# A decoder layer on one core: window products issued earlier over three tiles, sums moved, the group loop written out, and the query product in three rounded passes

**Profiler page.** The page is one execution under the profiler, slowest core; times in us unless marked ns, Lnnn a source line. Parts: engine busy times, 40 slices in busy tenths (PEclk is TensorE's granted clock), DMA queues, the critical chain, the costliest instruction groups (busy, mean ns, idle before and its releaser), DMA issues. The chain is left out here.

```text
span 1413.5 us, 23308 instructions
## 1 busy us (share of the span) xinstructions
PE 1223.1 (87%) x8032; PEld 1003.3 (71%) x8032; DVE 854.1 (60%) x1501; ACT 597.0 (42%) x987; POOL 652.9 (46%) x541
## 2 busy tenths in 40 slices
PE   5999798877897887888788699993699999999996
PEld 3655566666665665656656577772699999999996
DVE  3777336665435576344576334333788888888883
ACT  1343423433413343322334244441466666666662
POOL 5446127556216666114846422222345555555552
PEclk9999899998999899899899899996799999999998
DMA  7433201112011021110120321101656766666660
GB/s 183 126 117 108 56 19 41 24 19 70 16 26 31 13 39 33 42 31 11 39 33 19 121 41 41 32 19 22 213 188 232 238 231 233 225 219 221 206 199 5
DMA packets 95395, 133.59 MB, mean 95 GB/s; under 512 B 42394, under 2 KB 76908, under 8 KB 89411
## 3 DMA queue, kind: packets, MB, share of 16 engines
q1 hardware_dynamic: 79299, 111.30, 26.1%
q0 software_dynamic: 16000, 21.07, 5.5%
HBM read 113.04 MB, written 24.73 MB: 97 GB/s over the span
## 5 line engine op out<-in xcount | busy, mean ns | idle before, releaser
L1736 PE MATMUL psH<-xhigh,whigh 128*128 128x256 f32 x736 | 209.3, 284 | 7.9 <-DVE wlow L1584 6.5
L1736 PE MATMUL psH<-xlow,whigh 128*128 128x256 f32 x736 | 206.9, 281 | 0.0
L1736 PE MATMUL psH<-xhigh,wlow 128*128 128x256 f32 x736 | 206.9, 281 | 0.0
L450 POOL TENSOR_TENSOR ve<-mv,eps 128x2 f32<-128x2 f32 x32 | 6.2, 193 | 348.8 <-DVE mv L908 175.0
L1258 PE MATMUL psD<-vo,pT 128*128 128x128 f32 x1024 | 139.7, 285 | 31.2 <-DVE o L892 31.0
L1584 DVE TENSOR_TENSOR wlow<-staged,whigh 128x2048 fp32r<-128x2048 f32 x69 | 158.5, 2298 | 0.0
L1258 PEld LDWEIGHTS psD<-vo,pT 128*128 128x128 f32 x1024 | 130.2, 200 | 39.5 <-DVE o L892 24.6
L1736 PEld LDWEIGHTS psH<-xhigh,whigh 128*128 128x128 f32 x736 | 141.2, 192 | 8.6 <-issue 6.8
L1653 ACT ACTIVATE whigh<-staged 128x2048 fp32r<-128x2048 f32 x69 | 132.3, 1919 | 28.1 <-PEq L147 16.3
L1736 PEld LDWEIGHTS psH<-xlow,whigh 128*128 128x128 f32 x736 | 140.2, 190 | 0.0
L1736 PEld LDWEIGHTS psH<-xhigh,wlow 128*128 128x128 f32 x736 | 140.0, 190 | 0.0
(11 more groups left out here) (208 smaller groups left out, 2723.2 us busy)
## 6 DMA issues: line engine op xcount, KB each, us to landing
staged<-in_L_ffn_w SPq DMA_DIRECT2D x69, 1024.0 KB, 5.1
tokens<-out_rows POOLq DMA_DIRECT2D x32, 256.0 KB, 7.8
kT<-k_cols SPq DMA_DIRECT2D x16, 308.0 KB, 8.0
vo<-v_rows SPq DMA_DIRECT2D x16, 308.0 KB
xb<-in_x SPq DMA_DIRECT2D x32, 128.0 KB
b2s<-in_L_ffn_b SPq DMA_DIRECT2D x23, 128.0 KB
k_cols<-qT SPq DMA_DIRECT2D x4, 616.0 KB
v_rows<-pT SPq DMA_DIRECT2D x4, 616.0 KB
```

Source lines behind the costliest of these rows:

```text
L1736: ins = mm(psH[:, q % 2 * PAIR + c, part, :], lhs, rhs, start=i == 0, stop=i == len(passes) - 1)
```

**Timings so far.**

| | before |
|---|---|
| median of 3 runs | 1413.79 us (1408.73 to 1415.9) |
| profiled execution | 1415.32 us, span 1413.5 us |
| PE (TensorE) busy | 1223.1 us, 87% |
| DVE (VectorE) busy | 854.1 us, 60% |
| POOL (GpSimd) busy | 652.9 us, 46% |
| ACT (ScalarE) busy | 597.0 us, 42% |
| granted TensorE clock, mean | 0.946 of full speed |

**Task.**

```python
# local attention: windows of 8, 16 heads of 16, shift 4
q, k, v = split(roll(layernorm(x)) @ w_qkv + b_qkv)
attn = softmax(q @ k.T * 16 ** -0.5 + bias)
x = x + roll_back(attn @ v @ w_proj + b_proj)
# cross attention: 16 heads of 64
q = layernorm(x) @ Wq            # 256 -> 1024, the query product
x = x + softmax(q @ (context @ Wk).T * SCALE) @ (context @ Wv) @ Wo + bo
# experts: top-1 of 8
x = x + where(top1 == i, (a * sigmoid(g)) @ w2[i] + b2[i], 0)
```

**Patch.**

1. Local products go over three tiles instead of two (`tmp1` and the two tiles of `wk` and `wv`, which are free after the prologue), so GpSimd may be one more product ahead of the sums. `xw` no longer takes products after the first group, so the next windows are loaded and their statistics taken a turn earlier.
2. The q and k columns of all window pairs are computed ahead of the v columns, and GpSimd starts its products after those 8 items instead of all 12, within sequence 0 of the turn.
3. VectorE's sums stand at other places, many of them between sequence start, logits and maxima; choosing the expert comes behind all four maxima. The window exponential goes between query copies.
4. On TensorE the logits come ahead of the transposes for the query product.
5. The query product takes `wq_high x_high + wq_low x_high + wq_high x_low` (float32r) instead of one float32 product. ScalarE rounds, VectorE subtracts, also once for the weights in the prologue.
6. The hardware loop over turns 1 and 2 is written out.

```diff
-QKV_PARTS = {v: [(k // 3, k % 3) for k in ks] for v, ks in
-             {2: [0], 3: [1, 2], 4: [3, 4], 5: [5, 6], 6: [7, 8], 7: [9, 10, 11]}.items()}
+QKV_ORDER = [(pair, part) for pair in range(WS // 2) for part in range(2)] + [(pair, 2) for pair in range(WS // 2)]
+QKV_SCORES = 8
+QKV_PARTS = {v: [QKV_ORDER[k] for k in ks] for v, ks in
+             {1: [0], 2: [1, 2], 3: [3], 4: [4, 5], 5: [6, 7], 6: [8, 9], 7: [10, 11]}.items()}
...
-        products = [xw, tmp1]
+        first_products = [xw[:], tmp1[:]]
+        products = [tmp1[:], wk[:]..., wv[:]...]
+        def product_of_item(n, i):
+            return first_products[i % 2] if n == 0 else products[(n * TMP_ITEMS + i) % 3]
...
-            eng.wait_ge(consumed, item + 1)
+            eng.wait_ge(consumed, item + 1 if n == 0 else item)
...
 GpSimd, per sequence b of a turn
-   b 0: scores_of(0, 1) after norm2, on wd_done of all 12 items
-   b 1: scores_of(2), (3, 4, 5), (6, 7)   b 2: values_of(0, 1), (2, 3)   b 3: values_of(4), (5, 6, 7)
+   b 0: scores_of(0, 1, 2) on wd_done of 8 items, norm2, scores_of(3, 4, 5)
+   b 1: scores_of(6, 7)   b 2: values_of(0, 1), norm2, values_of(2, 3, 4, 5)   b 3: values_of(6, 7)
...
 ScalarE
+            def queries_rounded(j, b):
+                ps, value = full("XN2'", j, b)
+                then(act, nc.scalar.activation(x_high[:].rearrange("p k n -> p (k n)"), ps, copy), x_rounded, j + 2)
+                nc.scalar.activation(act_idle[:], ident[:, 0:1], copy).then_inc(a_done, 1)
...
+                if i == 1:
+                    act.wait_ge(weights, 16 * N_WEIGHTS)
+                    nc.scalar.activation(wq_high[:], wq, copy).then_inc(wq_rounded, 1)
...
 VectorE
+            def split_queries(j, b):
+                item, bank = A("XN2'", j, b)
+                dve.wait_ge(x_rounded, j + 2)
+                then(dve, nc.vector.tensor_tensor(x_low[:].rearrange("p k n -> p (k n)"), psA[:, bank, :],
+                                                  x_high[:].bitcast(F32).rearrange("p k n -> p (k n)"), ALU.subtract),
+                     x_split, j + 2)
...
-   b 1: sums 0-5 among head outputs   b 2: 6, 7 ahead, then scale, shift, divide, values 0, 1   b 3: values 2-7
+   b 0: score sums 0, 1 about start_sequence, 2 behind the logits, 3 behind maxima(0)
+   b 1: sums 4, 5 ahead, 6 among the head outputs, 7 behind start_sequence, scale, split_queries, shift
+   b 2: divide ahead, value sums 0, 1 among the head outputs, 2 behind the logits, 3 behind maxima(0)
+   b 3: value sums 4, 5 ahead, 6, 7 among the head outputs
                     if not last:
                         maxima(0, j, b)
                         maxima(1, j, b)
+                        maxima(2, j, b)
+                        maxima(3, j, b)
                     if not first:
                         choose(j - 1)
-                    if not last:
-                        maxima(2, j, b)
-                        maxima(3, j, b)
...
 TensorE
-                    for c in range(KC):
-                        ins = mm(ps[:, u * N:(u + 1) * N], wq[:, c, (2 * q + u) * P:(2 * q + u + 1) * P],
-                                 xT[:, c, :], start=c == 0, stop=c == KC - 1)
+                    cols = slice((2 * q + u) * P, (2 * q + u + 1) * P)
+                    passes = [(w[:, c, cols], x[:, c, :]) for w, x in
+                              ((wq_high, x_high), (wq_low, x_high), (wq_high, x_low)) for c in range(KC)]
+                    for i, (w, x) in enumerate(passes):
+                        if q == 0 and u == 0 and i == 2 * KC:
+                            pe.wait_ge(x_split, j + 2)
+                        ins = mm(ps[:, u * N:(u + 1) * N], w, x, start=i == 0, stop=i == len(passes) - 1)
...
-                    if not last:
-                        turn_normed(xn, "XN2'", j, b, normed2, j + 2)
                     if first:
...
                         logits("LOG", j, b, last)
                     if not last:
+                        turn_normed(xn, "XN2'", j, b, normed2, j + 2)
                         queries(0, j, b)
...
-            with pe.Fori(1, NG - 1) as g:
+            for g in range(1, NG - 1):
                 turn(g, True)
```

More of the change, by code:

```diff
@@ L82, in __init__ @@
     def __init__(self, eng, sem):
[L83 to L93, removed]
+        self.eng, self.sem, self.n = eng, sem, 0
     def done(self, ins):
@@ L98, in done @@
         self.n += 1
-        self.eng.wait_ge(self.sem, self.turn * self.per_turn + (self.before + self.n))
+        self.eng.wait_ge(self.sem, self.n)
 def then(eng, ins, sem, value):
@@ L159, in trunk @@
         wproj = sb("wproj", [P, KC, C])
-        wq = sb("wq", [P, KC, INNER])
+        wq_high = sb("wq_high", [P, KC, INNER], F32R)
+        wq_low = sb("wq_low", [P, KC, INNER], F32R)
         wk = sb("wk", [P, KC, INNER])
@@ L175, in trunk @@
         tmp1 = sb("tmp1", [P, WS, C])
-        products = [xw, tmp1]
+        first_products = [xw[:], tmp1[:]]
+        products = [tmp1[:], wk[:].rearrange("p k n -> p (k n)").rearrange("p (i c) -> p i c", i=WS),
+                    wv[:].rearrange("p k n -> p (k n)").rearrange("p (i c) -> p i c", i=WS)]
         idle = sb("idle", [P, 1])
         idle2 = sb("idle2", [P, 1])
+        act_idle = sb("act_idle", [P, 1])
         idle4 = sb("idle4", [P, 1])
@@ L199, in trunk @@
         zeros = sb("zeros", [P, 2])
-        xT = sb("xT", [P, KC, 2 * P])
+        x_high = sb("x_high", [P, KC, 2 * P], F32R)
+        x_low = sb("x_low", [P, KC, 2 * P], F32R)
         xT3 = sb("xT3", [P, KC, 2 * P])
@@ L261, in trunk @@
         ids_cleared, id_ready = sem("ids_cleared"), sem("id_ready")
+        wq_rounded, wq_split = sem("wq_rounded"), sem("wq_split")
+        x_rounded, x_split = sem("x_rounded"), sem("x_split")
         N_WEIGHTS = 7 + WS
@@ L270, in Dd @@
             return at(D_ORDER, D_FIRST, D_END, D_BANKS, name, j, b, last)
+        def product_of_item(n, i):
+            return first_products[i % 2] if n == 0 else products[(n * TMP_ITEMS + i) % 3]
         def product_count(n, i):
-            if isinstance(n, int) and n == 0:
+            if n == 0:
                 return (i // WS) * len(POOL_FIRST) + POOL_FIRST.index(i % WS) + 1
@@ L284, in make_product @@
                 w = probs[:, :, query * H:(query + 1) * H].unsqueeze(3).to_broadcast([P, WS, H, D1])
-                o = products[i % 2][:].rearrange("p k c -> p (k c)").rearrange("p (h d k) -> p k h d", h=H, d=D1)
+                o = product_tile.rearrange("p k c -> p (k c)").rearrange("p (h d k) -> p k h d", h=H, d=D1)
             else:
@@ L288, in make_product @@
                 w = qkv[:, query:query + 1, 0:C].to_broadcast([P, WS, C])
-                o = products[i % 2][:]
+                o = product_tile
             done(tensor_tensor(o, a, w, ALU.mult))
@@ L333, in _ @@
             load_tiles(1, 1)
-            sp.dma_start(wq[:], Wq.rearrange("(k p) n -> p k n", p=P)).then_inc(weights, 16)
+            sp.dma_start(wq, Wq.rearrange("(k p) n -> p k n", p=P)).then_inc(weights, 16)
             sp.dma_start(wo[:], Wo.rearrange("(k p) n -> p k n", p=P)).then_inc(weights, 16)
@@ L357, in turn @@
             def turn(g, more):
-                if more:
-                    sp.wait_ge(consumed, 2 + TMP_ITEMS * (g + 1))
-                    load_windows(g + 1)
+                if g == 0:
+                    sp.wait_ge(consumed, 2 + TMP_ITEMS)
+                    load_windows(1)
                 for b in range(GB):
                     j = g * GB + b
+                    if b == 1 and g + 2 < NG:
+                        sp.wait_ge(wa_full, (g + 1) * WA_ITEMS + 4)
+                        load_windows(g + 2)
                     if more or b < GB - 2:
@@ L477, in _ @@
             norm2(0)
-            add_projection_bias(1, 1, 32)
-            bias_x1(0, 0)
             pool.wait_ge(ids_cleared, 64)
@@ L487, in scatter_ids @@
                      id_ready, j + 1)
-                nc.gpsimd.tensor_tensor(idle2[:], eps[:, 0:1], eps[:, 0:1], ALU.add)
+                s.done(nc.gpsimd.tensor_tensor(idle2[:], eps[:, 0:1], eps[:, 0:1], ALU.add))
                 for half in range(2):
@@ L500, in store_tokens, with settle @@
                         .then_inc(tokens_stored[b % 2], 16)
+            def settle(g, b):
+                j = g * GB + b
+                if j > 0:
+                    store_tokens(j - 1, b - 1)
+                if j > 1:
+                    scatter_ids(j - 2, (b - 2) % GB)
             def turn(g, more):
@@ L505, in turn @@
                     j = g * GB + b
-                    first = isinstance(g, int) and g == 0 and b == 0
+                    first = g == 0 and b == 0
                     last = not more and b == GB - 1
@@ L518, in turn @@
                         norm3(j - 1)
-                    if more and b == 0:
[L520 to L530, removed]
+                    if more and b == 1:
+                        scores_of(6, 7)
+                    if more and b == 3:
```

(150 more changed lines are left out.)

20 lines of the change are left out of this document (6 added, 14 removed).

**Effect.** Run time went down by 4.8%.

The changed kernel takes 1345.33 us (1342.76 to 1345.97, 4 runs) against 1413.53 us (1408.73 to 1415.9, 4 runs), a ratio of 0.952 with a 95% interval of 0.949 to 0.955. It is 68 us faster, and the interval of the ratio is far from 1. The forecast was 1350 us.

What follows compares the result with a forecast made beforehand. TensorE was taken to set the pace but not always be fed. Savings of 40 + 8 + 15 + 22 less 11 and 4 gave 70 us, less 6 us for sums: 64 us off, so 1350 us, range 1312 to 1388 us.

Steps and rivals of the forecast that it cites:

- Head outputs and window work: TensorE's waits before the experts: 40 of 55 us for head outputs and 8 of roughly 18 us for window work go.
- Expert choice behind the four groups of maxima of the rough scores: Choosing the expert after the maxima takes away 1.2 of 2.41 us a sequence, 15 us in 13 sequences.
- Three rounded passes: Query product on TensorE: 22 us off for shorter matmuls, against 11 us for the new chain and 4 us in the prologue.
- 22 us less for shorter matmuls: Query product: 48 rounded passes take 6.0 us against 7.4 us a sequence, saving 1.4 us each, 22 us in 16.
- 11 us more for the copy and the split: Copy and subtraction ahead of the third pass, with logits filling the normed-row wait: 0.7 us net, 11 us in all.
- 4 us more for the prologue: Splitting the query weights in the prologue may add 4 us.
- 6 us more for sums that hold up the maxima: VectorE's moved sums now hold up the maxima, costing 6 us.
- The loop written out: Writing out the loop over turns 1 and 2 was taken as neutral.
- The strongest way to slower: 48 sums ahead of maxima and split put all their 110 us on TensorE's path: about 1454 us, unlikely (slower overall 0.05).

**Why the prediction came close, and which of its steps were wrong.**

The kernel went from 1413.5 to 1345.3 us, and the forecast was 1350 us. The main cause is that TensorE, which runs the matmuls, no longer waits for the cross attention's head outputs behind the local attention's products and sums in VectorE's queue: those waits fell from 54.8 to 4.8 us. That the total came out so well is luck: two errors of some 20 us nearly cancelled.

- **Head outputs and window work: forecast 48 us.** The mechanism was right. By difference this was about 52 us: 68 us measured, less 13 for the written-out loop and 22.5 for the expert choice, plus the 19.5 that the three passes lost. The loop was measured in the kernel before only. The cause was tested from the other side: with the old order, the loop written out, and GpSimd's products cut to half their size the kernel went from 1401.2 to 1361.0 us, 39 us by ratios. So late products from GpSimd can account for most of it. With them half as large 26.5 of 52.1 us of waits for head outputs were left, behind the sums and behind the softmax of the windows, which the change moves away too. The third product tile did little: with two tiles and all else changed the kernel took 1351.5 us, by ratio 3 us more, within the intervals. The earlier start of the products and the new places of VectorE's work are what remains. These two were not taken apart from each other.

- **Expert choice behind the four groups of maxima of the rough scores: forecast 15 us.** Right in kind, too small. With the choice put back between the maxima alone, the changed kernel took 1366.0 us, 22.5 us more by ratios. In its trace the waits for the maxima rose from 6.3 to 19.8 us and TensorE's busy time from 1201.7 to 1206.0 us. That trace is of its fastest run, 1361.2 us, so it accounts for less than the 22.5 us. The forecast took 2.41 us as the cost of each sequence. That was the longest of 22 waits, which came to 22.1 us in all.

- **Three rounded passes: forecast 22 us less for shorter matmuls, 11 us more for the copy and the split, net of what the logits cover, 4 us more for the prologue, and 6 us more for sums that hold up the maxima, so about nothing.** This step failed. With one float32 pass in their place, and the transposes for it ahead of the logits again, the changed kernel took 1327.5 us: the passes lose 19.5 us.

  The term most in error is the 22 us. At the full clock it was right, 7.1 against 5.8 us a sequence. But TensorE spent 129.9 us in the query product, and 131.3 us with one pass. The reason is the wait in front of it: for some microseconds after a wait of 3.72 us TensorE's granted clock was 0.50, and the passes came 0.21 us apart instead of 0.12 us. The waits were too small in the forecast as well. TensorE waits 29.3 us at the query product in 16 sequences, against 1.3 us with one pass, while its wait for the normed rows is 12.3 us shorter. That is 15.7 us net where the forecast had 11. Of the 29.3 us, 17.4 are for the low part of the query rows. In the waits of 3.7 us the VectorE instruction that makes it, the split, stood behind a late product of GpSimd (2.2 us) and a sum of 2.29 us, and in those of 1.9 us behind the statistics of the next windows. The forecast had named sums in front of the split, and given 6 us to those in front of the maxima.

  With the split moved ahead of that work and nothing else, the kernel took 1321.8 us, 22 us less than the change by ratios. The query product then filled 116.5 us. So three passes with an early split are as fast as one pass (ratios 0.9365 and 0.938, with overlapping intervals), and not shown to be faster. In the kernel before, three passes with an early split gave 1418.2 us, a ratio of 1.005. Of the 4 us for the prologue nothing is seen: the first transposes for a query product start at 146.3 us in both kernels.

  The Trainium skill, "TensorE: Matmul & The Clock Gate", section "Wait — 56ns, not 53.3ns?", puts matmuls back to back at N divided by 1.2 GHz at the low level and at N divided by 2.4 GHz plus about 2.5 ns at the high one. An estimate from that page for 256 columns is 213 and 109 ns. The trace agrees at the low level, with 0.427 us for two. At the high one it shows 0.24 us for two, 120 ns, and there the measurement decides.

- **The loop written out: forecast neutral.** Also wrong. Written out alone, in the kernel before, it gave a ratio of 0.991, 13 us. At the edge of a turn VectorE had stood idle 3.06 us for nothing that the profile shows. The rest is spread over the turns, and its cause stays open.

- **The strongest way to slower, that the 48 sums would hold up TensorE's path for 110 us,** came true for a few of them: those ahead of the split. For the others there is little room in the waits for head outputs and for maxima, 4.8 and 6.3 us in all.

So 20 us lost at the passes stood against 13 us from the loop and 7.5 us more than expected from the expert choice. The parts are differences of ratios on several chips, each uncertain by about 3 us, and they may act on one another.

**What to carry to other kernels.**

When two streams of work share an in-order engine, ask of each filler what stands behind it, not only whether the engine has time. A split of 0.69 us that TensorE waited for stood behind sums of 2.29 us, a wait for GpSimd and some statistics. Moving it ahead of them gave 22 us, although the waits for the maxima rose from 6.3 to 11.1 us. Cutting the supplier's work in half, with all else kept, tells a late supplier from a badly placed consumer in one run. Where one change bundles a schedule with a cheaper form of an operation, time the cheaper form alone. Here it hid a loss of 1.4% within a gain of 4.8%.

**What the runs showed of the hardware that was not expected.**

A wait on TensorE can cost more than its length. Behind 3.72 us idle the granted clock stood at 0.50 for the whole window from 495 to 499 us, and the same matmuls took 0.427 us by twos instead of 0.24 us. With the split moved ahead, 10.2 us of idle time went, and 14.0 us of busy time with it, 13.5 of them in the query product.

The length of the last wait alone does not tell whether the clock falls. Behind a copy wait of 0.75 us, at 490.60 us in the changed kernel, the matmuls still came at 0.34 us and less by twos. With the split moved ahead, at 400.37 us, the copy wait was 0.75 us too, but 1.96 us of idle time and four transposes came just before it. There the granted clock was 0.50 from 400.3 to 403.0 us.

A float32 matmul of 256 columns shows as two rows of 0.22 us at the full clock, three rounded passes as three of 0.12 us: per sequence 7.1 against 5.8 us from start to start. In the changed kernel the copy wait of 0.75 us and the shortest wait for the split, 0.45 us, alone take away 1.2 of these 1.3 us.

A hardware loop of only two turns, on five engines, cost 13 us against the same code written out.
